# Perceiver block on one core: context sums one tile later, a triangular solve with products split in PSUM, and key halves between the last rotations

## What was changed

PE's context sums (`cl`) move from tiles 2 and 6 to tiles 3 and 7, behind those tiles' scores, and ACT and DVE read them out (`vals`) behind the softmax of tiles 3 and 7 instead of ahead of it. The solve on POOL touches only the lower triangle that step `j` can alter, with its loop written out. In the delta query stage the masked products are written back to PSUM, where ACT and DVE then read them, so that the next products wait for the split (`p_lo`); and the weights are scaled in place by a second ACT pass, after which DVE's low half is a plain subtraction. The low halves of the key weights are made between the rotations of the last head, two and two, instead of behind them.

```diff
+        SCALED = ("dq",)
                 if what == "hi":
-                    split_hi(e, u, s, (i if PER[name] == 1 else m) + (UNIT0[name] // 2 + 1))
+                    split = split_hi_scaled if name in SCALED else split_hi
+                    split(e, u, s, (i if PER[name] == 1 else m) + (UNIT0[name] // 2 + 1))
+                elif name in SCALED:
+                    split_lo_scaled(e, u, s)
                 else:
                     split_lo(e, u, s)
...
                 rotate(h, 0)
+                if last:
+                    for piece in range(2):
+                        wk_lo_part(e, 0, piece)
                 if not first:
                     qr(h - 1)
                 rotate(h, 1)
                 if not last:
                     q(h + 1, 1 - hs)
+                else:
+                    for piece in (2, 3):
+                        wk_lo_part(e, 0, piece)
                 rotate(h, 2)
             heads(e, head)
-            for piece in range(4):
-                wk_lo_part(e, 0, piece)
...
-                    if r in (2, 6) and not first:
+                    if r in (3, 7) and not first:
                         cl(b * 2 - 2 + r // 4, r // 4, last)
...
-                    if r in (3, 7) and not first:
-                        vals(b * 2 - 2 + r // 4, r // 4, b - 1)
                     exp_(b * 8 + r, r)
...
                     hi(b, r, first)
+                    if r in (3, 7) and not first:
+                        vals(b * 2 - 2 + r // 4, r // 4, b - 1)
                     if r in (3, 7) and not last:
                         khi(b + 1, 1 - s, r // 7)
...
-            with e.Fori(0, T - 1) as j:
+            for j in range(T - 1):
                 e.wait_ge(sl_t, j + 1)
-                e.tensor_tensor(sU, sA[:, :, :, bass.ds(j, 1)].to_broadcast([P, 8, T, T]),
-                                sT[:, :, bass.ds(j, 1), :].to_broadcast([P, 8, T, T]), ALU.mult).then_inc(sl_u, 1)
+                new = [P, 8, T - 1 - j, j + 1]
+                e.tensor_tensor(sU[:, :, j + 1:, 0:j + 1], sA[:, :, j + 1:, j:j + 1].to_broadcast(new),
+                                sT[:, :, j:j + 1, 0:j + 1].to_broadcast(new), ALU.mult).then_inc(sl_u, 1)
                 e.wait_ge(sl_u, j + 1)
-                e.tensor_tensor(flat(sT), flat(sT), flat(sU), ALU.subtract).then_inc(sl_t, 1)
+                e.tensor_tensor(sT[:, :, j + 1:, 0:j + 1], sT[:, :, j + 1:, 0:j + 1], sU[:, :, j + 1:, 0:j + 1],
+                                ALU.subtract).then_inc(sl_t, 1)
...
                 e.wait_ge(q2_rd, h)
+                e.wait_ge(p_lo, h)
             blocks(e, bank(4, 2), (chunk_of(KH, h), chunk_of(KL, h)), (qdh, qdl), p_mm0)
...
-                e.activation(chunk_of(KH, h), gm, ACT.Copy).then_inc(p_hi, 1)
+                e.activation(chunk_of(KH, h), bank(4, 2), ACT.Copy).then_inc(p_hi, 1)
...
-                e.tensor_tensor(gm.rearrange("p (g n) -> p g n", g=G8), bank(4, 2).rearrange("p (g n) -> p g n", g=G8),
-                                bc(upto[:, :], G8), ALU.mult).then_inc(p_ms, 1)
+                prod = bank(4, 2).rearrange("p (g n) -> p g n", g=G8)
+                e.tensor_tensor(prod, prod, bc(upto[:, :], G8), ALU.mult).then_inc(p_ms, 1)
...
-                e.tensor_tensor(chunk_of(KL, h), gm, chunk_of(KH, h), ALU.subtract).then_inc(p_lo, 1)
+                e.tensor_tensor(chunk_of(KL, h), bank(4, 2), chunk_of(KH, h), ALU.subtract).then_inc(p_lo, 1)
```

## The program it belongs to

```python
x = x + xattn(layernorm(x), ctx_512, ...)      # rotary latent attention, 16 heads, 16 batches
x = x + deltanet(layernorm(x), ...)            # this stage's core:
#   q, k, v = silu(causal_conv(x @ W));  beta = sigmoid(x @ Wb)
#   per sequence of 16 steps:  u = beta * (v - k.S);  S += k u^T;  o = q.S
#   o = rmsnorm(o) * g_norm;  o @ Wo
x = x + ffn(layernorm(x), ...)                 # three linear layers with relu
# xattn core:
q_r = einsum(rope(q_big), W_qr);  k_r = einsum(rope(kv_c), W_kr)
attn = softmax(einsum(q_r, k_r))
ctx_c = einsum(attn, rope(kv_c));  ctx_lat = einsum(ctx_c, w_kc_kv);  out = ctx_lat @ Wo.T
```

## The kernel as it stood

| what | value |
|---|---|
| time, median of 3 runs | 2836.84 us (2831.64 to 2839.36) |
| profiled execution | 2835.13 us, span 2833.3 us, mean granted clock 0.965 |
| PE / DVE / ACT / POOL busy | 91% / 51% / 34% / 37% |
| chain that ended last | PE 49%, issue 20%, DVE 13%, POOL 9%, ACT 8% |
| PE waiting for DVE L961 before L819, 560 to 1000 us | 40.8 us in 30 waits |
| solve loop on POOL, products and subtractions | 67.3 us and 73.9 us |
| weights' low half, DVE L155, 1415 to 1700 us | 58.3 us in 16, 3644 ns each |
| the same line over the whole kernel | 216.1 us in 144, 1502 ns each |
| 1580 to 1660 us, busy | PE 68.19, DVE 70.15, ACT 27.56, POOL 65.55 us of 80 |

### One profiled run, no edit

One profiled execution on the slowest core, in us unless ns is written; L12 is line 12 of the kernel. 1 busy time (PEld: TensorE's weight loads), 2 busy tenths in 40 slices (PEclk: granted clock), 3 DMA queues, 4 the chain that ended last, 5 costly groups with the idle time before them and its releaser, 6 DMA issues.

```text
span 2833.3 us, 40297 instructions
## 1 busy us (share of the span) xinstructions
PE 2573.3 (91%) x15404; PEld 1257.8 (44%) x15404; DVE 1438.2 (51%) x1532; ACT 959.9 (34%) x1190; POOL 1046.5 (37%) x487
## 2 busy tenths in 40 slices
PE   4999996699999899799997889999996999999999
PEld 1333332355455444345454555555442444444444
DVE  8566666666666611477768965665216221111111
ACT  4122211566666511244443344454113331211111
POOL 5567676566666412400079924342323000000000
PEclk8999998799999999899998899999998999999999
DMA  3011112454444431111120012111110111111111
GB/s 122 32 39 40 47 47 84 111 104 107 107 106 102 88 124 45 37 41 43 50 47 30 23 36 52 33 33 31 60 51 23 52 52 53 46 51 52 59 68 59
DMA packets 208073, 169.08 MB, mean 60 GB/s; under 512 B 173312, under 2 KB 177152, under 8 KB 207888
## 3 DMA queue, kind: packets, MB, share of 16 engines
q1 hardware_dynamic: 190256, 164.99, 20.7%
q0 software_dynamic: 1088, 2.16, 0.5%
q10 hardware_dynamic: 16672, 1.12, 0.4%
HBM read 128.32 MB, written 6.36 MB: 48 GB/s over the span
## 4 chain that ended last, share of the span: by engine, by line
PE 49%; issue 20%; DVE 13%; POOL 9%; ACT 8%; DMA 0%; ACTq 0%; DVEq 0%; POOLq 0%; SPq 0%
PE ps L165 44%; POOL arena L634 4%; DVE small L946 3%; POOL arena L1536 2%; DVE wlo L155 2%; PE ps L1128 1%; DVE arena L1119 1%; DVE arena L334 1%; ACT arena L921 1%; ACT ps L909 1%; ACT arena L931 1%; POOL wlo L151 1%; ACT arena L937 1%; DVE arena L338 1%; DVE arena L598 1%
## 5 line engine op out<-in xcount | busy, mean ns | idle before, releaser
L165 PE MATMUL ps<-arena,whi 128*128 128x512 f16 x5120 | 1332.4, 383 | 77.1 <-DVE arena L338 62.2
L165 PEld LDWEIGHTS ps<-arena,whi 128*128 128x128 f16 x5120 | 498.3, 99 | 709.3 <-issue 108.6
L165 PE MATMUL ps<-arena,wlo 128*128 128x512 f16 x2560 | 768.4, 382 | 0.0
L155 DVE SCALAR_TENSOR_TENSOR wlo<-wst,whi 128x1024 f16<-128x1024 f32 x144 | 216.1, 1502 | 709.5 <-ACT whi L136 709.5
L136 ACT ACTIVATE whi<-wst 128x1024 f16<-128x1024 f32 x144 | 151.9, 1056 | 866.2 <-PE ps L165 839.7
L165 PEld LDWEIGHTS ps<-arena,wlo 128*128 128x128 f16 x2560 | 252.3, 99 | 307.8 <-issue 10.3
L634 POOL TENSOR_TENSOR arena<-arena 128x1024 f32<-128x1024 f32 x96 | 225.4, 2370 | 133.9 <-DVE arena L598 133.9
L598 DVE TENSOR_TENSOR arena<-ps,arena 128x1024 f32<-128x1024 f32 x192 | 221.4, 1217 | 90.3 <-PE ps L536 90.3
L789 PE MATMUL ps<-arena 128*128 128x512 f16 x768 | 192.0, 388 | 6.4 <-DVE consts_sb L956 4.2
L804 PE MATMUL ps<-arena 128*128 128x512 f16 x768 | 176.1, 379 | 0.5 <-DMA arena<-consts_sb 0.5
L1119 DVE SCALAR_TENSOR_TENSOR arena<-ps,vecs_sb,arena 128x960 f32<-128x960 f32 x144 | 165.3, 1148 | 12.9 <-DVE arena L1119 12.3
(11 more groups left out here) (130 smaller groups left out, 2701.8 us busy)
## 6 DMA issues: line engine op xcount, KB each, us to landing
wst<-wstream SPq DMA_DIRECT2D x160, 512.0 KB, 3.5
arena<-ctx SPq DMA_DIRECT2D x32, 512.0 KB, 4.0
arena<-abstream SPq DMA_DIRECT2D x16, 384.0 KB, 4.3
arena<-xT SPq DMA_DIRECT2D x8, 512.0 KB, 7.0
arena<-wk SPq DMA_DIRECT2D x8, 512.0 KB, 7.8
arena<-xT SPq DMA_DIRECT2D x1, 4096.0 KB, 12.4
out<-arena SPq DMA_DIRECT2D x8, 512.0 KB, 2.9
arena<-abstream SPq DMA_DIRECT2D x16, 192.0 KB, 2.4
```

Source lines behind the costliest of these rows:

```text
L155: e.scalar_tensor_tensor(out=wlo[:, s, :], in0=wst[:, s, :], scalar=W_SCALE, in1=whi[:, s, :], op0=ALU.mult, op1=ALU.subtract).then_inc(w_ ...
L165: mm = e.matmul(dst[:, c * HALF:(c + 1) * HALF], w, x[:, k0 + k, c * HALF:(c + 1) * HALF], start=(first and k == ks[0] and a == 0), stop=( ...
```

## Measured

Change in run time: -3.3%.

The changed kernel takes 2739.29 us (median of 4 runs, 2737.84 to 2745.32) against 2834.92 us before (2831.64 to 2839.36): a ratio of 0.9666, 95% interval 0.9645 to 0.9686. The profiled execution took 2739.17 us with a span of 2737.4 us, 95.9 us less than before.

| stretch | before | after | gain |
|---|---|---|---|
| start of the span to attention's first exponential | 514.77 | 504.65 | 10.1 |
| attention: first exponential to the output layer's first matmul | 490.4 | 447.5 | 42.9 |
| output layer and delta keys, to the gram loads on POOL | 420.2 | 420.3 | -0.1 |
| gram loads to the end of the delta query stage | 278.1 | 235.1 | 43.0 |
| the rest, to the end | 1129.8 | 1129.8 | 0.0 |

The account below looks back on a forecast made before the run. PE alone sets the pace nowhere: the ACT-DVE chain, DVE operations held by POOL's solve and the key halves do. Terms of 39, 36 and 6 us sum to 81, 76 kept: likeliest 2761 us, between 2740 and 2788.

Parts of the forecast that it names:

- 39 us in attention: Attention: read-out after the tile's softmax starts the exponential 2.0 us earlier, about 1.3 us remain, over thirty half batches 39 us.
- 36 us in the delta query stage: Delta query stage: six heads return to about 15 us and three gain a little from reading PSUM, 36 us.
- 6 us at the last rotary head: Last rotary head: 10.89 us of key halves leave the chain, part returns as a later last rotation, 6 us.
- 5 us held back for new waits: Whole kernel: the terms sum to 81 us, of which 76 are kept to allow for the new waits.
- PE's wait as room enough: Attention: PE's wait of 1.56 us before the context sums leaves room for the about 1.3 us gained per half batch.
- estimated at 40 us: POOL's solve loop: the triangle keeps 680 of 3840 matrix elements over 15 steps, so 40 us instead of 141.
- 15.0 us from two heads: Delta query stage: two heads behind the solve start 15.0 us apart; six heads return to about that, from 19.4 each.
- gain a little: Delta query stage: three heads gain a little from reading PSUM, within the stage's 36 us.
- The extra ACT pass and the new wait fit beside PE: Delta query stage: the extra ACT pass and the wait for the split should fit beside PE's 15 us.
- a later last rotation: Last rotary head: part of the 10.89 us of key halves returns this way, leaving 6 us.
- The way in which it could have ended slower: Bank held 0.6 us in 30 half batches, products' wait 2 us in 16 heads, slow triangle: about 2860 us, chance 0.03.

## Looking back

### Why the prediction was right, and which of its steps were wrong

The forecast was 2761 us, 76 us faster: 39 us in attention, 36 us in the delta query stage, 6 us at the last rotary head, less 5 us held back for new waits. The kernel took 2739.29 us, 96 us faster, at the very edge of the stated range (0.7 us under its lower end of 2740 us). Two causes give 43 us each: in attention, ACT's read-out of the context sums and PE's making of them no longer stand ahead of the next tile's softmax; in the delta query stage, POOL's triangular steps are so short that DVE is held up far less. The direction and the three places were right, and all three terms were too low: the gains were 42.9, 43.0 and 10.1 us. Nothing was given back in the stages around them. The 5 us held back were not needed in sum, although the new wait and the added pass did cost some 10 us of the delta query stage.

**Attention, the largest cause together with the solve: right place, size a tenth low, one half of the cause left out.** It was said that the chain that passes from ACT to DVE and back sets the pace, and that moving the read-out of the context sums behind the softmax of its tile frees 2.0 us per half batch, of which about 1.3 us stay. The exponential of tile 3 now starts 0.63 us after the copy ahead of it instead of 2.68 us, so 2.05 us are freed, and 42.9 us over 30 half batches are 1.43 us each. But the forecast credited all of it to the read-out and took PE's wait as room enough. With the read-out late and the sums still early on PE, attention took 483.7 us, 6.7 us less than before: DVE's next maximum waited 1.19 us for PE's scores, which stood behind the sums. PE's wait ahead of the sums, 44.4 us, looks like the whole gain, and was not its cause: with the sums late on PE and the read-out still early the kernel took 2783.41 us, attention 489.1 us as before (490.4 us), and PE waited 44.1 us as before. So neither move alone gives more than 7 us and both give 43 us: the read-out lets the next maximum come early, and the sums have to stand behind the scores so that there are scores to take it from. PE is busy for 428 of the 448 us that are left.

**The triangular solve: the right cause, undersized.** POOL's loop was estimated at 40 us and takes 34.9 us, instead of 146.4 us. While POOL works on 2048 elements an instruction, a DVE operation with both operands in SBUF ends 1.08 us after POOL's running instruction, whenever it was started; with POOL's instructions at about 1.2 us the wait is as short as they are. The triangle alone, with the rest of the delta query stage as before and the other stages changed, cut the stage from 278.1 us to 224.9 us, 53 us, and the kernel took 2727.01 us. The term that was mis-sized is the price of a head that is bound by PE. It was taken as 15.0 us from two heads right behind the old solve, one of which ran its projection in 11.88 us, with a granted clock of 0.90 over that head; at a granted clock of 1.00 PE needs 10.38 us for the projection and 3.07 us for the products, 13.45 us in all. With the triangle alone the heads behind the solve run at that; in the changed kernel they alternate between 13.45 and 14.35 us. Of the whole change's 43.0 us in this stage 27.2 us are idle time of PE that went and 15.8 us are busy time of PE, whose granted clock in the stage rose from 0.87 to 0.95. The forecast's 36 us also held some 10 us for three heads that were to "gain a little" from reading the products in PSUM; beside the triangle that gave nothing (225.8 us with the products in PSUM, 224.9 us with them in SBUF).

**"The extra ACT pass and the new wait fit beside PE": wrong.** With the triangle in place, masking in PSUM and scaling the weights cost 10 us of the stage, 235.1 us against 224.9 us without them. Scaling the weights, which adds an ACT pass of 1.04 us a head, is what costs: with the weights split as before, the products still in PSUM and PE still waiting for their split, the stage took 225.8 us. With the pass, the split of the products, for which PE's next products now wait, ends just as PE ends the projection, and PE's next 24 products take 2.15 us in place of 1.34 us in every second head behind the solve. Longer block products are 4.6 us of the difference (31.3 us busy against 26.7 us), PE's idle time ahead of them 3.9 us (13.2 us against 9.3 us). That the products take longer because the prefetching of their weights is lost is only argued: the records show no weight load running ahead of those products for 0.59 us. With the square solve, on the other hand, the second part is worth 24.6 us (278.1 us before, 253.5 us with the square solve put back into the changed kernel), since it leaves DVE fewer operations that POOL can hold. The two parts cure the same ill, and their gains do not add. The whole times do not show the 10 us: their ratios to the kernel before are 0.9639 without both and 0.9668 without the scaling, against 0.9666 with both, and the intervals overlap. Only the stage's length in the traces shows them.

**Last rotary head: the right cause, undersized, and one step wrong.** It was said that part of the 10.9 us comes back as a later last rotation. That rotation did end later, at 481.1 instead of 475.9, but POOL's additions behind it took 4.64 us instead of 6.60 us and ended at 485.8 as before (485.7), while the context's load, for which the key weights' halves were the gate, came 10.2 us earlier. With the halves put back behind the rotation attention started 9.5 us later. So the load, not the rotation, was the end of that chain, and nothing was paid back.

**The way in which it could have ended slower** was a bank held by the later read-out and a wait of 2 us for the products in each of 16 heads, with slow strided operations on POOL. The first did not come about: PE's waits ahead of the next queries are a single one of 7.3 us in the changed kernel and a single one of 5.9 us before, and those for the sums fell to 4.0 us. The second did in small. The third did not: POOL's largest triangle operations, 512 elements a partition, took 1.15 and 1.26 us.

### What to carry to other kernels

A wait of the busiest engine names the one it waits for, not the cause: move work in the chain that makes it late, then see that the waiting engine's own order lets the gain through, for each alone can be worth almost nothing. Where DVE and POOL worked on SBUF side by side here, a DVE operation with two SBUF operands paid for the rest of POOL's running instruction, up to 5.5 us in place of 1.2 us. So fewer elements per POOL instruction and a PSUM operand on DVE are two cures of one ill, and what is done for the second (here the added ACT pass) may be a cost once the first is there. When a stage goes over to another bound, price it by that engine's steady work at its full granted clock (13.45 us a head here), not by the first instances behind a stall (15.0 us).

### What the runs showed of the hardware that was not expected

DVE's operation with two SBUF operands is held to the end of POOL's running instruction, not slowed in proportion: it ended 1.08 us after POOL's, both with instructions of 4.5 us and with short ones. In the kernel before, all 22 such operations that start in the solve's loop end 1.07 to 1.10 us after the POOL instruction that ran when they started. Timeline of the changed kernel, POOL and then DVE:

```profile
1449.03 1.25 POOL L1269 TENSOR_TENSOR arena<-arena 128x480 f32<-128x480 f32 x1
```

```profile
1449.30 2.07 DVE L1341 TENSOR_TENSOR arena<-arena 128x1024 f16<-128x1024 f32 x1 [1.21 <-ACT arena L1315]
1451.31 1.23 DVE L1333 TENSOR_TENSOR arena<-ps,arena 128x1024 f32 x1
```

POOL's ends at 1450.28, DVE's at 1451.37, 1.09 us later; 1.22 us is what the same operation takes when POOL is idle. The Trainium skill, "SBUF — State Buffer", section "Who interferes with whom", says of DVE's 2-port modes that whoever issues first gets the shared pair for the whole instruction and the other fully blocks; these lines show the same for a subtraction with two SBUF inputs. Not every POOL instruction held DVE so: inside POOL's power of 128x128 elements, which took 21.91 us, two operations of DVE with two SBUF operands took 1.23 and 1.22 us, as with POOL idle. There the measurement goes against a hold for the whole instruction; why that one did not hold DVE, no run shows. Timeline of POOL and then of DVE:

```profile
1398.20 21.91 POOL L1256 TENSOR_TENSOR arena<-arena 128x128 f32<-128x128 f32 x1
```

```profile
1406.21 1.23 DVE L1341 TENSOR_TENSOR arena<-arena 128x1024 f16<-128x1024 f32 x1 [1.90 <-ACT arena L1315]
1411.66 1.22 DVE L151 TENSOR_TENSOR wlo<-wst,whi 128x1024 f16<-128x1024 f32 x1 [2.20 <-ACT wst L140]
```

A signal that came just as PE ended its work cost more than the time by which it was late: with the split that ended at 1501.40 the products started 0.10 us after the projection's end, and the 24 products took 0.81 us longer than those whose split had come earlier.
